# Turning the later tiles of a feed-forward block in two pairs instead of one run of four

### What does this kernel compute?

```python
def _L0_ffn_ref(x, w_gate, w_up, w_down):
    gate = jnp.einsum('bsd,hd->bsh', x, w_gate)
    up = jnp.einsum('bsd,hd->bsh', x, w_up)
    gated = jax.nn.silu(gate) * up
    return jnp.einsum('bsh,dh->bsd', gated, w_down)
...
x = x + _L0_ffn_ref(_layernorm(x, axis=-1), L0_ffn_w_gate, L0_ffn_w_up, L0_ffn_w_down)
```

### What was edited?

In the first block each unit's four later tiles are split: the first two are turned between the unit's gate and up matmuls, the other two stay behind the down product (in the first unit, which has no down product, behind the up matmuls). ScalarE and VectorE take the first two tiles ahead of the unit's silu and multiplication, and the other two where all four stood. Nothing else is changed.

```diff
@@ scalar, group
                             par, s = m % 2, (NB * g + t) * MC + m
+                            if isinstance(g, int) and g == t == 0:
+                                for tile in later_tiles(m)[0:2]:
+                                    turn_high(tile)
                             act.wait_ge(up_full, s + 1)
...
                             if isinstance(g, int) and g == t == 0:
-                                for tile in later_tiles(m):
+                                for tile in later_tiles(m)[2:]:
                                     turn_high(tile)
@@ vector, group
+                            if first and t == 0:
+                                for tile in later_tiles(m)[0:2]:
+                                    turn_low(tile)
                             dve.wait_ge(silu_done, s + 1)
...
                             if first and t == 0:
-                                for tile in later_tiles(m):
+                                for tile in later_tiles(m)[2:]:
                                     turn_low(tile)
@@ tensor, up(n, m): behind the three terms of gate (j == 0) or up (j == 1)
+                        if j == 0 and isinstance(n, int) and n == 0:
+                            for t in later_tiles(m)[0:2]:
+                                ln.turn(pe, gu_ps[:, 1, :, :], t)
                     mm.then_inc(up_full, 1)
@@ tensor, first block
                     up(0, m)
                     if m:
                         down(0, m - 1)
-                    for t in later_tiles(m):
+                    for t in later_tiles(m)[2:]:
                         ln.turn(pe, gu_ps[:, 1, :, :], t)
```

### What does the profiler show before the change?

How to read it: one execution, slowest core, us unless ns; L and a number is a source line. 1 busy time by engine, 2 the same in 40 slices (tenths; PEclk the granted TensorE clock), 3 DMA queues, 4 the chain that set the end, 5 groups by cost and what they waited for, 6 DMA issues and landing times. The chain is left out here.

```text
span 2075.7 us, 28041 instructions
## 1 busy us (share of the span) xinstructions
PE 1922.6 (93%) x10181; PEld 1440.3 (69%) x10182; DVE 1085.4 (52%) x1635; ACT 773.8 (37%) x1333; POOL 445.6 (21%) x381
## 2 busy tenths in 40 slices
PE   4899999997899999999979999994999999999996
PEld 3344444433688888888868878873898988898874
DVE  6888888884423223233365656565444444443442
ACT  2577777776212112121133333321332333332331
POOL 3222211200000000000027777751020120221111
PEclk7899999998899999999989999996999999999998
DMA  7444433311100101000147899963342443442431
GB/s 200 78 81 81 79 76 74 60 20 62 61 0 0 61 0 61 0 0 20 39 115 209 238 232 242 237 168 132 111 123 81 116 114 101 135 132 75 114 96 21
DMA packets 90739, 199.49 MB, mean 96 GB/s; under 512 B 16649, under 2 KB 26985, under 8 KB 90633
## 3 DMA queue, kind: packets, MB, share of 16 engines
q1 hardware_dynamic: 80088, 176.88, 31.2%
q0 software_dynamic: 8960, 18.89, 4.9%
q10 hardware_dynamic: 1584, 2.36, 0.6%
HBM read 151.14 MB, written 23.33 MB: 84 GB/s over the span
## 5 line engine op out<-in xcount | busy, mean ns | idle before, releaser
L471 DVE TENSOR_REDUCE a_maxima<-a_ring 128x2 f32<-128x1024 f32 x256 | 305.2, 1221 | 35.4 <-PE a_ring L621 35.4
L381 ACT ACTIVATE a_weights<-a_score_ps 128x512 f32<-128x512 f32 x468 | 254.2, 595 | 104.3 <-PE a_score_ps L649 98.8
L1692 PE MATMUL c_y<-c_toeplitz,c_kv_hi 128*128 128x512 f32 (+2 forms) x768 | 215.1, 361 | 0.7 <-ACT c_v_t L1488 0.7
L1033 DVE TENSOR_TENSOR f_inter<-f_silu,f_gu_ps 128x512 f32<-128x512 f32 x64 | 44.0, 688 | 320.3 <-ACT f_silu L943 320.3
L2133 DVE TENSOR_TENSOR e_inter<-e_silu,e_unit 128x320 f32<-128x320 f32 (+1 forms) x88 | 50.8, 578 | 261.7 <-PE e_unit L2196 240.8
L943 ACT ACTIVATE f_silu<-f_gu_ps 128x512 f32<-128x512 f32 x64 | 38.3, 598 | 377.8 <-PE f_gu_ps L1075 377.8
L2056 POOL DMA_INDIRECT out<-e_y,r_add_rows x40 | 64.7, 1618 | 502.7 <-DVE e_y L2150 493.9
L2196 PE MATMUL e_unit<-e_x_hi,e_gu_hi 128*128 (+1 forms) x704 | 157.9, 346 | 8.4 <-issue 7.4
L1692 PEld LDWEIGHTS c_y<-c_toeplitz,c_kv_hi 128*128 128x128 f32 x768 | 136.4, 191 | 34.6 <-DVE c_prod L1602 12.6
L2196 PE MATMUL e_unit<-e_x_lo,e_gu_hi 128*128 (+1 forms) x704 | 158.3, 347 | 0.0
L2196 PE MATMUL e_unit<-e_x_hi,e_gu_lo 128*128 (+1 forms) x704 | 158.1, 347 | 0.0
(11 more groups left out here) (278 smaller groups left out, 3573.4 us busy)
## 6 DMA issues: line engine op xcount, KB each, us to landing
r_raw<-in_experts SPq DMA_DIRECT2D x64, 768.0 KB, 4.3
r_raw<-in_ctx_heads SPq DMA_DIRECT2D x128, 256.0 KB, 5.8
c_toeplitz<-k_split SPq DMA_DIRECT2D x32, 512.0 KB, 8.0
f_raw<-in_ffn SPq DMA_DIRECT2D x16, 768.0 KB, 6.6
a_ctx_raw<-in_ctx SPq DMA_DIRECT2D x8, 512.0 KB, 3.5
a_stack0q<-a_qk_hi SPq DMA_DIRECT2D x64, 64.0 KB, 2.3
a_stack1k<-a_qk_hi SPq DMA_DIRECT2D x64, 64.0 KB, 2.3
a_stack1q<-a_qk_hi SPq DMA_DIRECT2D x64, 64.0 KB, 2.3
```

The lines of the kernel that those rows point to most:

```text
L381: act.activation(weights[:, step % 2, 2 * u + half, :], score_ps[:, (2 * pair + half) % BANKS, :], ACT.Exp, scale=SCALE).then_inc(exp_done, 1)
L471: dve.tensor_reduce(maxima[:, h // 8, :, h % 8 // 2, tc], unit_banks(("max", m, i)), AX.X, ALU.max).then_inc(taken, 1)
L1033: dve.tensor_tensor(inter[:, par, :], silu[:, par, :], gu_ps[:, bank(g, t, m), 1, :], ALU.mult).then_inc(mult_done, 1)
L1692: pe.matmul(y[:, mc * P:T], products[:, h % 2, mc, cols], toeplitz[:, slot, part, 0:T - mc * P], start=(mc == k == 0), stop=False)
```

### How long did it take before?

| | |
|---|---|
| median of 3 runs | 2079.29 us (2077.39 to 2080.51) |
| profiled execution, its time and span | 2077.42 us, 2075.7 us |
| TensorE busy, mean granted clock | 1922.6 us (93% of the span), 0.961 |
| VectorE, ScalarE, GpSimd busy | 52%, 37%, 21% |
| 509.0 to 580 us, first block and start of the second | see the rows below |
| granted clock, 527.20 to 533.80 us (gate, up and down matmuls) | 1.00 |
| granted clock, 520.60 to 524.20 and 524.20 to 527.20 us (turns, then gate matmuls) | 0.50, 0.53 |
| granted clock, 539.90 to 544.00 us (gate matmuls) | 0.50 |
| granted clock, 555.80 to 560.50 us (gate matmuls) | 0.50 |

### Faster or slower?

About level: a run takes 0.47% less time than it did.

| | before | after |
|---|---|---|
| median of 13 runs each | 2077.39 us (2069.90 to 2087.33) | 2068.44 us (2063.78 to 2073.57) |
| ratio after to before | | 0.9953, 95% interval 0.9940 to 0.9966 |
| profiled execution, its time and span | 2077.42 us, 2075.7 us | 2068.65 us, 2066.9 us |
| mean granted clock | 0.961 | 0.964 |

The kernel became faster by 9.0 us between the medians; by the interval of the ratio, 7.1 to 12.5 us.

A forecast was written before the change was run, and what follows sets the result against it. The prediction took the first block's feed-forward to be bound by the loop of turning across TensorE, ScalarE and VectorE. Shorter waits of 5.5 us plus half a microsecond of clock made 6 us, giving 2073.3 us, range 2070.2 to 2076.3.

The forecast's parts named there:

- The waits, said to be worth 5.5 us: First block, stretches from turns to next gate matmul: 19.5 us in all would become about 14.0, 5.5 us less.
- the 4.1 us that was said: First block, third stretch: 1.03 us for the pair in the gate plus 3.1 us, where 5.7 us stood before.
- The clock, said to give half a microsecond: TensorE's clock around the first block's shorter gaps: half a microsecond of gain, making 6 us in all.
- The loss that was named: Second unit: matmuls rather than turns run through the slow stretch, costing about 1 us.
- what could be given back: Two shorter gaps of about 2 us may partly keep the clock up, giving back 1 to 4 us.
- The strongest way to no change: Each shorter gap still brings the whole slow stretch: gain shrinks by 4 us, time near 2077.8 us; same 0.21.
- The starting point: Time of the kernel before, 2079.29 us, from which the predicted 6 us gain was taken.
- the range: Whole kernel: predicted time between 2070.2 and 2076.3 us around 2073.3; faster 0.74, same 0.21, slower 0.05.

### Why was the prediction right in its direction and waits, and wrong in its size?

The first block (512 tokens) is worked in units: the gate and up matmuls of one chunk of hidden features, then the down product of the chunk ahead. The main cause of the gain: in each of the first three units, the high and low parts of two tiles, and the norms of the two tiles behind them, now run on ScalarE and VectorE under TensorE's up matmuls instead of behind them. That shortened the first block from 57.84 to 50.61 us, 7.2 us, and the rest of the feed-forward, 500.54 us in both traces, passed it on whole. Of the 7.2 us, 5.5 are shorter waits and 1.7 are TensorE's clock. With only TensorE's order changed, and ScalarE and VectorE taking all four tiles behind silu and multiplication as before, the block took 56.23 us and the kernel 2076.86 us, against 2079.09 for the kernel before in the same comparison (ratio 0.9988, 0.9974 to 1.0002): what pays is the early taking and norming, not where the transposes stand.

- *The waits, said to be worth 5.5 us.* Right in mechanism and nearly in size. The three stretches between a unit and the next gate matmul, 19.5 us before, were to become 14.0 us with the pair in the gate counted in. They became 13.4: 4.66 + 1.13, 3.11 + 1.01 and 2.70 + 0.79 us. The last is below the 4.1 us that was said because tiles 14 and 15 have no norm to follow them, and its pair in the gate ran at full clock. With the clock held at 1.00 in both kernels by matmuls in the gaps, the same stretches came to 18.6 and 12.9 us, 5.7 us apart, so some 0.4 of the 6.1 us are not waits; the blocks took 50.46 and 44.93 us, 5.5 us apart.
- *The clock, said to give half a microsecond.* Too small; this is the step that failed: it gave 1.7 us. Filling the gaps gained 7.4 us in the kernel before and 5.7 us in the changed one. Counted from behind the first unit, where the filling begins, it gained 6.7 and 4.2 us, so the shorter gaps gave back 2.5 us; 0.8 us went the other way in the first unit, which no filled gap precedes and which took 7.83 to 9.27 us in three traces with the same order on TensorE. The loss that was named is there: the second unit's gate and up matmuls took 8.10 us beside their turns, 6.84 before, 1.26 us more. But the third unit's took 7.25 instead of 7.51 and the fourth's 5.54 instead of 8.10, as the gap of 1.66 us ahead of it left the clock at 1.00. The prediction named 1 to 4 us as what could be given back and about 1 us as the loss, and took half a microsecond as their balance without working it out.
- *The strongest way to no change, that each shorter gap brings the whole slow stretch.* It did not come: one unit ran all its 12 gate matmuls at 0.50 (5.26 us), the next ran its own at a mean of 0.61 (4.40 us), the last none.
- *The starting point and the range.* The sum stood on 2079.29 us, the median of three runs within 3.1 us of each other. Thirteen runs gave 2077.39 us and a spread of 17 us. Of the 4.9 us between 2073.3 and 2068.44, 1.9 are this, 1.2 the block (7.2 instead of 6.0), and 1.7 are in no stage that the change touches. With 1.2 us more of clock the range would have begun at 2069.0 us, still above the measured time; from the median of thirteen runs it would have begun at 2068.3 us, just below it. The starting point thus put the time out of the range more than the clock did.
- *What stays open.* The interval of the whole gain, 7.1 to 12.5 us, holds the 7.2 us of the block only at its edge. Whether the other 1.7 us are spread between executions or a lasting effect was not settled. For spread speaks that the long convolution and routing took 371.6 to 381.5 us in five traces with the same code there, with no order that follows the change, and that the time of whole runs goes with the granted clock: in 14 further runs of the kernel before, the fastest (2069.1 us) had a mean of 0.967 and the slowest (2083.88 us) 0.959. Also, the block's own clock part was read from one execution of each kernel.

### What carries over to other kernels?

Where an in-order loop of three engines makes TensorE wait behind a unit, look for a place inside the unit where a part of that loop's work can already run under matmuls; moving only the transposes there left 1.6 us of the 7.2 here, so move the order of the engines behind them too. Price a gap on TensorE twice: its length, and the matmuls behind it that run at half clock. Filling the gaps with matmuls whose product is thrown away measures the second price by itself; here it was 6.7 us for the old kernel, nearly as much as the change took from the block. Compare from the first filled gap on: ahead of it, one trace and another of the same code differed by up to 1.4 us.

### What did the runs show of the hardware?

In these traces the length of a gap alone does not tell whether the clock falls. In the kernel before, the second and the third run of turns (transposes of four tiles) have the same gaps, 1.43 and 0.40 us. In the second run the last four transposes stood at a granted clock of 0.50, in the third at 1.00:

```profile
537.32 1.11 PE L812 MATMUL f_gu_ps<-f_ident,f_normed 128*128 128x128 f32 x4 [0.40 <-DVE f_normed L800]
...
553.64 0.66 PE L812 MATMUL f_gu_ps<-f_ident,f_normed 128*128 128x128 f32 x4 [0.40 <-DVE f_normed L800]
```

Behind a further gap of 1.46 and 1.51 us the gate matmuls stood at 0.50 in both. In the changed kernel a gap of 1.66 us between turns and gate matmuls was followed by 1.00, and one of 2.08 us by a fall only after the first four matmuls.

At the low level, 1.2 GHz, here at a granted clock of 0.50, four matmuls of 512 columns started 1.71 us apart in the changed kernel (525.90 to 527.61 us), 427 ns each. The Trainium skill, page "TensorE: Matmul & The Clock Gate", section "Part 1: The HAM clock gate", gives 426.7 ns from start to start for this; the trace agrees. At 2.4 GHz the same section of the Trainium skill gives 215.7 ns; here, at a granted clock of 1.00, four took 0.91 us (560.74 to 561.65 us in the changed kernel), 227 ns each, and the trace decides.
